# The last feed-forward stage with one masked softmax, a second small one for the register rows, and values stationary in column pairs

**Trace summary.** The page is one execution under the profiler, slowest core; times in us unless marked ns, Lnnn a source line. Parts: engine busy times, 40 slices in busy tenths (PEclk is TensorE's granted clock), DMA queues, the critical chain, the costliest instruction groups (busy, mean ns, idle before and its releaser), DMA issues. The chain is left out here.

```text
span 2948.8 us, 68628 instructions
## 1 busy us (share of the span) xinstructions
PE 2626.8 (89%) x25956; PEld 2228.8 (76%) x25956; DVE 1729.1 (59%) x4341; ACT 1364.3 (46%) x2569; POOL 695.1 (24%) x911
## 2 busy tenths in 40 slices
PE   7999999999999999977589999998555678999973
PEld 6888888888888888867468888887344557888862
DVE  4566656666566665666756555555643447666526
ACT  4555555555555555536445565654000014555541
POOL 1323123232132231220065544450020111010100
PEclk9999999999999999988789999999767689999985
DMA  4011111011110111007321111110363532444210
GB/s 156 17 49 39 51 52 45 20 52 39 51 51 14 52 39 39 14 23 274 106 91 64 64 64 64 59 42 2 124 248 142 197 128 90 135 130 130 71 35 20
DMA packets 64248, 227.22 MB, mean 77 GB/s; under 512 B 12012, under 2 KB 21952, under 8 KB 58368
## 3 DMA queue, kind: packets, MB, share of 16 engines
q1 hardware_dynamic: 59104, 198.39, 19.2%
q10 hardware_dynamic: 2528, 16.16, 1.4%
q0 software_dynamic: 2304, 8.39, 0.8%
HBM read 196.85 MB, written 26.05 MB: 76 GB/s over the span
## 5 line engine op out<-in xcount | busy, mean ns | idle before, releaser
L416 PE MATMUL l0x_psum<-l0x_fast 128*128 128x512 f32 x1764 | 433.6, 398 | 3.5 <-DVE l0x_fast L629 2.3
L416 PEld LDWEIGHTS l0x_psum<-l0x_fast 128*128 128x128 f32 x1764 | 324.4, 189 | 69.3 <-DVE l0x_fast L629 2.6
L551 ACT ACTIVATE l0x_sbuf<-l0x_sbuf 128x896 f32<-128x896 f32 x224 | 233.6, 1043 | 231.6 <-DVE l0x_sbuf L649 231.6
L1508 ACT ACTIVATE l3x_sbuf<-l3x_psum 128x512 f32<-128x512 f32 x392 | 221.1, 599 | 197.5 <-PE l3x_psum L1449 190.7
L1576 DVE CUSTOM_DVE_ANT_0 l3x_sbuf<-l3x_psum,key_bias,l3x_sbuf 128x896 f32<-128x896 f32 x224 | 249.5, 1150 | 91.5 <-PE l3x_psum L1431 76.7
L396 PE MATMUL l0x_psum<-l0x_fast 128*128 128x448 f32 x1344 | 293.9, 368 | 4.3 <-POOL l0x_fast L748 4.3
L396 PEld LDWEIGHTS l0x_psum<-l0x_fast 128*128 128x128 f32 x1344 | 253.4, 189 | 29.1 <-issue 4.4
L649 DVE CUSTOM_DVE_ANT_0 l0x_sbuf<-l0x_psum,l0x_sbuf 128x896 f32<-128x896 f32 x224 | 249.0, 1149 | 21.8 <-PE l0x_psum L431 21.7
L783 POOL TENSOR_TENSOR l0x_sbuf<-l0x_sbuf 128x2 f32<-128x2 f32 x112 | 32.2, 287 | 898.8 <-ACT l0x_sbuf L568 898.8
L635 DVE TENSOR_TENSOR l0x_fast<-l0x_psum,l0x_fast 128x448 fp32r<-128x448 f32 x224 | 136.8, 616 | 140.0 <-ACT l0x_fast L526 140.0
L1447 PE MATMUL l3x_psum<-l3x_fast,key_bias 128*128 128x256 f32 x784 | 208.2, 295 | 0.7 <-DVE l3x_fast L1586 0.7
(11 more groups left out here) (697 smaller groups left out, 5364.4 us busy)
## 6 DMA issues: line engine op xcount, KB each, us to landing
last_keys<-ctx_high SPq DMA_DIRECT2D x84, 224.0 KB, 3.0
l1f_sbuf<-in_L_ffn_W SPq DMA_DIRECT2D x16, 1024.0 KB, 7.8
l2f_sbuf<-in_L_ffn_W SPq DMA_DIRECT2D x16, 1024.0 KB, 8.6
l0x_sbuf<-in_ctxT SPq DMA_DIRECT2D x14, 896.0 KB, 6.2
l0x_sbuf<-in_ctx_rows SPq DMA_DIRECT2D x14, 896.0 KB, 4.3
ctx_high<-l0x_fast SPq DMA_DIRECT2D x14, 896.0 KB, 7.8
ctx_low<-l0x_fast SPq DMA_DIRECT2D x14, 896.0 KB, 10.3
l1x_sbuf<-in_ctxT SPq DMA_DIRECT2D x14, 896.0 KB, 4.9
```

Source lines behind the costliest of these rows:

```text
L416: mm = pe.matmul(ps[:, :], x[:, c, t * T:(t + 1) * T], weights[w][:, c, :], start=(j == 0), stop=(j == len(products) - 1))
L551: act.activation(self.p[:, (2 * m + a) % 4, 0:width], self.sm[:, a, 0:width], ACT.Exp, scale=-1.0, bias=self.negm[:, n % 2, 2 * pr + a:2 * ...
L1508: act.activation(p[:, u % R, :, :, :].rearrange("p h a t -> p (h a t)"), ps_t[slot["tiles", u]][:, :], ACT.Exp).then_inc(s.sem("p"), 1)
```

**Timings so far.**

| | us |
|---|---|
| median of 3 runs | 2951.34 |
| lowest, highest | 2949.74, 2951.85 |
| the profiled execution, its own time | 2950.51 |
| span of its profile | 2948.8 |
| TensorE busy in the span | 2626.8 (89%) |
| VectorE busy in the span | 1729.1 (59%) |
| ScalarE busy in the span | 1364.3 (46%) |

**Computes.**

```python
q, k, v = split(x @ W_qkv)                                 # 16 heads of 16
sim = (normed(q_g) * normed(q[:, REG:])).sum(-1).mean(-1)  # REG = 5
pos = (sim - sim.min()) / (sim.max() - sim.min()) > 0.9    # the class of a token
logits = einsum('bqhd,bkhd->bhqk', q * scale, k)
def masked_attn(tok_mask):                 # register keys are always allowed
    key_mask = concatenate([ones(REG), tok_mask])
    a = softmax(where(key_mask, logits, -inf))
    return einsum('bhqk,bkhd->bqhd', a, v)
x_pos, x_neg = masked_attn(pos), masked_attn(~pos)
reg_out = (x_pos[:, :REG] + x_neg[:, :REG]) * 0.5
tok_out = where(pos, x_pos[:, REG:], x_neg[:, REG:])
x = x + concatenate([reg_out, tok_out]) @ W_proj + b_proj
```

**Modification.** Instead of two softmaxes of every row, one is formed with a mask in which a row sees the keys of its own class and the register keys (`apart`). The register rows, which see both classes, take class one in it, with their share halved (`share`); their other half comes from a second, small softmax of 80 rows (16 heads by 5 rows), whose scores are a product of their own (`qr`, `ps_2`). The masked scores and the row's extreme value come from one VectorE instruction for each head (`tensor_tensor_reduce` with an accumulated output), and the exponential on ScalarE, head by head, subtracts that value and accumulates the row sum itself. Groups are interleaved over the engines. The per-head query copies, the copy of turned queries and keys and the copies of the values move from VectorE to ScalarE. In the values' products the values are the stationary operand, 32 columns wide (two heads, one of them zero), and the turned probabilities move; the result arrives already turned, so the turning before the output projection goes. The bias is added to x ahead of the projection's end.

```diff
--- before.py
+++ after.py
@@ -1984,84 +1984,210 @@
             op.dve(dve, link)
+class PairedValues:
+    def __init__(self, s, ps_y):
+        self.s, self.ps_y = s, ps_y
+        self.v, self.yT = s.sb("v_pairs", [128, 16, 32]), s.sb("yT", [128, DC, T])
+    def slot(self, w):
+        return self.v[:, :, :].rearrange("p (i w) e -> p i w e", w=2)[:, :, w, 16 * w:16 * w + 16]
+    def dve_clear(self, dve):
+        dve.memset(self.v[:, :, :], 0.0).then_inc(self.s.sem("v_clear"), 1)
+    def act(self, act, v):
+        s = self.s
+        act.wait_ge(s.sem("v_clear"), 1)
+        for w in range(2):
+            act.activation(self.slot(w), v.rearrange("p (i w e) -> p i w e", w=2, e=16)[:, :, w, :], ACT.Copy).then_inc(s.sem("v_pairs"), 1)
+    def pe(self, pe, c, probs, more=None):
+        s = self.s
+        pe.wait_ge(s.sem("v_pairs"), 2)
+        for w in range(2):
+            for i in range(4):
+                h = 8 * c + 2 * i + w
+                mm = pe.matmul(self.ps_y[32 * i:32 * i + 32, c * T:(c + 1) * T], self.v[:, h, :], probs(h),
+                               start=(w == 0), stop=(w == 1), skip_group_check=True)
+        if more is not None:
+            for w in range(2):
+                for i in range(4):
+                    h = 8 * c + 2 * i + w
+                    mm = pe.matmul(self.ps_y[32 * i:32 * i + 32, c * T:c * T + more[1]], self.v[:, h, :], more[0](h),
+                                   start=False, stop=(w == 1), skip_group_check=True)
+        mm.then_inc(s.sem("y_ps"), 1)
+    def dve(self, dve):
+        s = self.s
+        for c in range(DC):
+            dve.wait_ge(s.sem("y_ps"), c + 1)
+        dve.tensor_copy(self.yT[:, :, :], cols(self.ps_y)).then_inc(s.sem("yT"), 1)
 def stage_l3_ffn(nc, A, x, ident):
     REG = 5
+    R = 16 * REG
     with Stage(nc, "l3f") as s:
-        hd = SmallHeads(s, A, x, ident, "L3_ffn_W_kqv", q_scale=0.25)
-        op = OutProjection(s, A, x, ident, "L3_ffn_W_proj", hd.ps_a, hd.ps_b, bias="L3_ffn_b_proj")
-        smp, smn = SmallSoftmax(s, "smp"), SmallSoftmax(s, "smn")
...
+        hd = SmallHeads(s, A, x, ident, "L3_ffn_W_kqv")
+        wo, bo = s.sb("wo", [128, DC, D]), s.sb("bo", [128, D])
...
+        apart, bn = s.sb("apart", [128, T]), s.sb("bn", [128, T])
+        reg, share, own = s.sb("reg", [128, 1]), s.sb("share", [128, 1]), s.sb("own", [128, 1])
+        far, hm4 = s.sb("far", [128, 1]), s.sb("hm4", [128, 8])
+        qr = s.sb("qr", [128, DC, 16, REG])
+        sm, p, pT = s.sb("sm", [128, 16, T]), s.sb("p", [128, 16, T]), s.sb("pT", [128, 16, T])
+        negm, l = s.sb("negm", [128, 16]), s.sb("l", [128, 16])
+        sm2, p2, p2T = s.sb("sm2", [R, T]), s.sb("p2", [R, T]), s.sb("p2T", [128, R])
+        negm2, l2 = s.sb("negm2", [R, 1]), s.sb("l2", [R, 1])
         ps_y, ps_m = s.ps("ps_y"), s.ps("ps_m")
-        vals = SmallValues(s, hd, smp.p, ps_y)
+        ps_2 = hd.ps_b[0:R, 256:256 + T]
+        pv = PairedValues(s, ps_y)
         block = s.block()
...
         @block.tensor
         def _(pe):
+            def scores(g):
+                pe.wait_ge(s.sem("qd"), 4 * g + 4)
+                pe.matmul(hd.ps_h[g][:, :], hd.qkT[:, 2 + g // 2, :], hd.qd[:, 4 * g:4 * g + 4, :],
+                          start=True, stop=True).then_inc(s.sem("scores"), 1)
             hd.pe_project(pe)
-            hd.pe_scores(pe)
+            pe.wait_ge(s.sem("qk"), 1)
+            pe_transposes(pe, hd.ps_a, hd.qkv, ident, 4).then_inc(s.sem("qkT_ps"), 1)
+            scores(0)
             pe.wait_ge(s.sem("sim"), 1)
             pe.matmul(ps_m[0:1, 0:T], sim[:, 0:1], ident[:, :], start=True, stop=True).then_inc(s.sem("srow_ps"), 1)
+            scores(1)
             pe.wait_ge(s.sem("pos"), 1)
             pe.matmul(ps_m[:, 128:256], A["ones"][0:1, :], pos[:, :], start=True, stop=True)
             pe.matmul(ps_m[:, 256:257], pos[:, :], A["ones"][0:1, 0:1], start=True, stop=True).then_inc(s.sem("pos_ps"), 1)
-            vals.pe(pe, s.sem("mixed"), lambda g: g + 1)
-            op.pe(pe)
+            pe.wait_ge(s.sem("qr"), 2)
+            pe.wait_ge(s.sem("v_pairs"), 2)
+            for c in range(DC):
+                mm = pe.matmul(ps_2, qr[:, c, :, :].rearrange("p h r -> p (h r)"), hd.qkT[:, c, :], start=(c == 0), stop=(c == DC - 1))
+            mm.then_inc(s.sem("scores2"), 1)
+            scores(2)
+            scores(3)
+            def turned(g):
+                pe.wait_ge(s.sem("p"), g + 1)
+                for h in range(4 * g, 4 * g + 4):
+                    mm = pe.transpose(hd.ps_h[g][:, (h % 4) * T:(h % 4 + 1) * T], p[:, h, :], ident[:, :])
+                mm.then_inc(s.sem("pT_ps"), 1)
+            def values(c):
+                pe.wait_ge(s.sem("pT"), 2 * c + 2)
+                pv.pe(pe, c, lambda h: pT[:, h, :], (lambda h: p2T[:, REG * h:REG * h + REG], REG))
+            turned(0)
+            pe.wait_ge(s.sem("p2"), 1)
+            pe.transpose(hd.ps_a[:, 0:R], p2[:, :], ident[0:R, 0:R]).then_inc(s.sem("p2T_ps"), 1)
+            turned(1)
+            pe.wait_ge(s.sem("p2T"), 1)
+            turned(2)
+            values(0)
+            turned(3)
+            values(1)
+            pe.wait_ge(s.sem("wo_in"), 16)
+            pe.wait_ge(s.sem("yT"), 1)
+            pe_dense(pe, hd.ps_b[:, 0:D], lambda c: pv.yT[:, c, :], lambda c: wo[:, c, :]).then_inc(s.sem("out_ps"), 1)
         @block.scalar
         def _(act):
             hd.nx.act(act)
             act.wait_ge(s.sem("n2"), 1)
-            act.activation(nrm[:, :, :], n2[:, :, :], ACT.Sqrt).then_inc(s.sem("nrm"), 1)
-            smp.act(act)
-            smn.act(act)
-            vals.act(act)
+            act.activation(nrm[:, 1, :], n2[:, 1, :], ACT.Sqrt).then_inc(s.sem("nrm"), 1)
+            act.wait_ge(s.sem("qkv_ps"), 1)
+            pv.act(act, hd.ps_b[:, 0:D])
+            act.wait_ge(s.sem("n2"), 2)
+            act.activation(nrm[:, 0, :], n2[:, 0, :], ACT.Sqrt).then_inc(s.sem("nrm"), 1)
+            act.wait_ge(s.sem("qkT_ps"), 1)
+            act.activation(hd.qkT[:, :, :], cols(hd.ps_a, 4), ACT.Copy).then_inc(s.sem("qkT"), 1)
+            act.wait_ge(s.sem("hm4"), 1)
+            act.wait_ge(s.sem("qkT"), 1)
+            for h in range(16):
+                act.activation(hd.qd[:, h, :], hd.qkT[:, h // 8, :], ACT.Copy, scale=hm4[:, h % 8:h % 8 + 1]).then_inc(s.sem("qd"), 1)
+            def exp(g):
+                for h in range(4 * g, 4 * g + 4):
+                    act.wait_ge(s.sem("max"), h + 1)
+                    act.activation(p[:, h, :], sm[:, h, :], ACT.Exp, scale=-1.0, bias=negm[:, h:h + 1],
+                                   accum_out=l[:, h:h + 1]).then_inc(s.sem("exp"), 1)
+            def turned(g):
+                act.wait_ge(s.sem("pT_ps"), g + 1)
+                act.activation(pT[:, 4 * g:4 * g + 4, :], cols(hd.ps_h[g], 4), ACT.Copy).then_inc(s.sem("pT"), 1)
+            exp(0)
+            act.wait_ge(s.sem("max2"), 1)
+            act.activation(p2[:, :], sm2[:, :], ACT.Exp, scale=-1.0, bias=negm2[:, 0:1], accum_out=l2[:, 0:1]).then_inc(s.sem("exp2"), 1)
+            exp(1)
+            turned(0)
+            exp(2)
+            turned(1)
+            exp(3)
+            turned(2)
+            turned(3)
         @block.vector
         def _(dve):
             link = linker(dve, s.sem("dve_steps"))
-            hd.dve_project(dve, link)
-            dve.sem_inc(s.sem("qkv_ready"), 1)
-            hd.dve_heads(dve)
+            hd.nx.dve(dve, link)
+            pv.dve_clear(dve)
+            link(dve.memset(far[:, :], -FAR))
+            link(dve.memset(qr[:, :, :, :], 0.0))
+            finish(dve, dve.tensor_scalar(hm4[:, :], A["head_mask"][:, :], 0.25, None, ALU.mult), s.sem("hm4"))
+            p3 = prod[:, :].rearrange("p (h e) -> p h e", h=16)
             dve.wait_ge(s.sem("guide_in"), 16)
+            link(dve.tensor_tensor(prod[:, :], guide[:, :], guide[:, :], ALU.mult))
+            dve.tensor_reduce(n2[:, 1, :], p3, AX.X, ALU.add).then_inc(s.sem("n2"), 1)
+            dve.wait_ge(s.sem("reg"), 1)
+            link(dve.tensor_scalar(share[:, :], reg[:, :], -0.5, 1.0, ALU.mult, ALU.add))
+            dve.wait_ge(s.sem("n2"), 1)
+            dve.wait_ge(s.sem("qkv_ps"), 1)
+            finish(dve, dve.tensor_copy(hd.qkv[:, 0:512], hd.ps_a[:, :]), s.sem("qk"))
             q = hd.qkv[:, D:2 * D]
-            p3 = prod[:, :].rearrange("p (h e) -> p h e", h=16)
-            for i, (a, b) in enumerate(((q, q), (guide[:, :], guide[:, :]), (q, guide[:, :]))):
-                link(dve.tensor_tensor(prod[:, :], a, b, ALU.mult))
-                link(dve.tensor_reduce(n2[:, i, :] if i < 2 else dot[:, :], p3, AX.X, ALU.add))
-            dve.sem_inc(s.sem("n2"), 1)
-            dve.wait_ge(s.sem("nrm"), 1)
+            link(dve.tensor_tensor(prod[:, :], q, q, ALU.mult))
+            finish(dve, dve.tensor_reduce(n2[:, 0, :], p3, AX.X, ALU.add), s.sem("n2"), 2)
+            link(dve.tensor_tensor(prod[:, :], q, guide[:, :], ALU.mult))
```

(69 more changed lines are left out.)

**Predicted.** The prediction took VectorE to bound the last stage's softmax, busy 30.31 of 31.60 us. Savings of 17.5, 7 and 5.5 us sum to 30, about one returned by handovers, giving 2922 us, range 2916 to 2929.

**Outcome.** New time over old: 0.9886, so faster.

The changed kernel took 2918.35 us (median of 4 runs, 2916.37 to 2921.86); its time is 0.9886 of that of before, 95% interval 0.9873 to 0.9898. That is 33 us less; forecast were 29 us less, 2922 us, with a range of 2916 to 2929.

A forecast was written before the change was run, and what follows sets the result against it.

The forecast's parts named there:

- the softmax: Last stage, the softmax stretch: 14 us, an estimate, where 31.6 stood, about 17.5 us less.
- the part ahead of it: Last stage before the softmax: query copies to ScalarE, class row held up less, coefficients gone; about 7 us less.
- the part behind it: Last stage after the softmax: values' products of 6.65 us leave 2 us, turning the result goes; about 5.5 us less.
- the 1 us set aside for handovers: Last stage: handovers that the forecast did not count should return about one us of the 30 saved.
- the narrow instructions: Softmax, per head: 350 + 84 ns on VectorE, 396 + 189 ns on ScalarE; 7.4 and 9.9 us with the small softmax.
- ScalarE's last group: End of the softmax: VectorE and ScalarE alternate by groups, and the end waits for this group; stretch stepped to 14 us.
- coefficients that go: Ahead of the softmax: the coefficients of the two softmaxes are dropped, part of the about 7 us less.
- way to the other side: Last stage: engines do not overlap, small instructions cost more; 37 us more than forecast, 2959 us; chance of slower 0.01.

**Why the prediction was right.**

The forecast was 2922 us, the time 2918.35 us. The main cause is the one that it named: the stage is the end of the program, VectorE bounded its softmax (30.33 us busy of 31.64), and the change took two thirds of VectorE's work there away (9.88 us are left). The stretch of the softmax fell from 31.64 to 11.35 us, 20.3 of the 32.2 us that the stage lost (59.80 to 27.65). In all the stage lost 3.2 us more than the 29 forecast, and part of that nearness is luck, since misses cancel: the softmax gave some 2.7 us more, the part ahead of it 1.1 us less, the part behind it 0.4 us more, and the 1 us set aside for handovers did not come back.

**Both the number of softmaxes and their form count.** With a second full softmax put back in the new, fused form (mask and maximum in one VectorE instruction, subtraction and row sum in ScalarE's exponential) the stretch was 21.53 us; with one softmax in the old wide form it was 17.35 us. So going from two to one is worth 14.3 us in the old form (31.64 to 17.35) and 10.2 us in the fused (21.53 to 11.35); fusing is worth 10.1 us with two and 6.0 us with one. Taken first, the number is worth far more than the form; taken second, as much. The figures that start from 31.64 us hold the new order of the groups as well. The alternation of the engines can have given little by itself: VectorE stood idle for only 1.3 us of the old stretch.

**The mis-sized term: the narrow instructions.** The forecast took a maximum for 350 + 84 ns and an exponential for 396 + 189 ns, main instruction and read-out of the accumulated value one after the other, and came to 7.4 us on VectorE and 9.9 us on ScalarE, and to 14 us for the stretch. In the changed kernel the maxima start 0.27 us apart and the exponentials 0.39, with the read-outs inside: 17 of them are 4.6 and 6.6 us. On VectorE, the fullest engine, that is 2.8 us less, about what the stretch fell below the forecast (2.7 us). The trace of before could have told it for the maxima: in the stage whose durations the forecast took, two of them start 0.28 us apart.

```profile
2048.63 0.35 DVE L649 CUSTOM_DVE_ANT_0 l1x_sbuf<-l1x_psum,l1x_sbuf 128x128 f32<-128x128 f32 x1
...
2048.91 0.35 DVE L649 CUSTOM_DVE_ANT_0 l1x_sbuf<-l1x_psum,l1x_sbuf 128x128 f32<-128x128 f32 x1
```

A duration in a row is not the distance at which an instruction can follow another of its kind; start times show that. The forecast also had the end of the stretch wait for ScalarE's last group. That was near: VectorE waits 1.06 us for it, but TensorE comes free of the first half's products at nearly the same moment (2910.20 us to VectorE's 2910.08), so that either would have held up the last turning.

**Ahead of the softmax, 5.9 us of the 7 forecast.** The forecast counted on query copies that leave VectorE, a class row (the row of similarities from which TensorE and VectorE form the tokens' classes) that no longer waits for all four groups of scores, and coefficients that go. The class row did begin 5.84 us after the projection in place of 11.24, but the forecast had no term for the one group of scores that still stood before it: it took 2.07 us at half clock, and the row waited 2.2 us. With the copies back on VectorE, 3.9 us of work, the similarity was ready 4.7 us later but that wait went, and the softmax began 2.5 us later; with the class row formed ahead of the scores it began 2.3 us earlier than in the changed kernel, in one execution.

**Behind it, 5.9 us of the 5.5 forecast.** The forecast left 2 us of the 6.65 us of products and took off 1 us for turning the result. The products after the last turning took 1.30 us with the register rows' half, and the turning with its copy had cost 1.2 us; against that, ScalarE's copy of the last turned probabilities (0.61 us) now stands alone on the path, where the kernel before hid it behind other products. These misses nearly cancel. With the probabilities stationary again the products after the last turning took 3.59 us in place of 1.07, at half clock both times, and turning the result came back. The Trainium skill, page "TensorEngine Tiling (Array Packing)", section "Performance Considerations", advises for a moving operand of 32 columns to swap the two operands and use four column tiles; this trace agrees, with about a third of the time for operands of 16 columns taken in pairs. No run here tells the swap from the column tiles.

**The parts add up.** With the softmax part alone changed, and the copies and the values' products as before, the stage took 36.70 us, 23.1 of the 32.2 us: 17.7 in the softmax stretch, 3.5 ahead of it and 1.9 behind it, where the new order of the work tells. The products' form (6.6 us in the stretches that it touches) and the copies (2.5 us) are the rest. The forecast's way to the other side, each head waiting in turn for three engines, did not show: of the 11.35 us of the changed stretch VectorE is busy for 9.88 and ScalarE for 8.43, so they work at the same time for some 7 us.

**What to carry to other kernels.**

Where one engine is busy for nearly all of a stretch that nothing else overlaps, first look for work that masks make redundant: a row that needs one of two results need not form both, and the few rows that need both can have a small product of their own. Price instructions in a row by the distance of their starts, not by the sum of their rows. When work leaves the bounding engine, look at what the other engine's queue now has in front of the next result: taking the class row ahead of two groups of products was worth 2 us of a stage of 28, in one execution.

**What the runs showed of the hardware.**

On VectorE a fused maximum of 128x128 shows 343 to 351 ns in the changed kernel, and the next one starts 270 ns after it, with the read-out of its accumulated value (79 to 87 ns) beside the start of the next; on ScalarE an exponential shows 386 to 402 ns and the next starts some 390 ns after it, with a read-out of 187 to 191 ns inside.

TensorE's clock at the end of the stage differed between executions. The last stretch ran at a granted 0.50, the lower of its two levels (1.2 GHz), in all kernels but one. In the kernel with its one softmax in the old wide form it was 0.51 during the last turning, then rose to 1.00 (2.4 GHz) during the wait for the turned probabilities' copy, and the output projection took 1.12 us, against 2.06 us at half clock. The work just before does not tell the two apart: in that kernel and in the changed one TensorE had done the third group's turning, the first half's products and the last turning in an unbroken 3.3 us, and only in one did the clock rise. In the kernel before, TensorE was busy for 6.64 of the 6.66 us of the values' products, and the clock was 0.50 through them and through the output projection that followed. In the same way the first group of scores took 1.12 us in two runs, at 1.00, and up to 2.08 us in others. What decides it these runs do not show.
